# Two mixtures of experts: an earlier router, eight weight places, and weight addresses read without range tests

## The edit

In the first mixture all 8 fixed weight sets are loaded at the start into 8 places (three new ones in tiles that are idle there), and no place is loaded twice by SyncE. In the second, batch 0's router steps and scatter come some 4 to 5 attention steps sooner; tiles that lay in the way of the weight loads move elsewhere, so that those start sooner; batch 1's logits, ranks and slots are placed between the product groups of batch 0; the reading of the 31 addresses has no range tests; and the output is stored in 4 pieces instead of 2.

```diff
-    W_RING = 5
+    W_RING = 8
...
-        pack += [SC[:].rearrange("p s k -> p (s k)")[:, s * PACK0:(s + 1) * PACK0] for s in range(W_RING - 3)]
+        pack += [SC[:].rearrange("p s k -> p (s k)")[:, s * PACK0:(s + 1) * PACK0] for s in range(2)]
+        pack += [VBD[:].rearrange("p b c k -> p (b c k)")[:, s * PACK0:(s + 1) * PACK0] for s in range(2)]
+        pack += [PTC[:].rearrange("p c k -> p (c k)")[:, 0:PACK0]]
...
-        SM = HA
+        SM = [v[:, s * 512:(s + 1) * 512] for v in (YT[:], XNS[:].rearrange("p u d -> p (u d)")) for s in range(2)]
...
-        YS = sc_flat[:, 1024:2048].rearrange("p (s k) -> p s k", s=2)
+        YS = OT
...
-        SQ_AT = 45
+        SQ_AT = 41
...
-            for i in range(W_RING, E0):
-                sp.wait_ge(b_yo, i - W_RING + 1)
-                sp.dma_start(pack[i % W_RING], t["L0_ffn_packed"][i]).then_inc(b_w[i % W_RING], 16)
...
                 if 8 <= r < 13:
                     experts_in(2 * (r - 8), 2 * (r - 8) + 2, 0)
+                if r == 13:
+                    experts_in(19, 27, 1)
 
             sp.wait_ge(d_hi, 3 * NG)
             sp.wait_ge(d_lo, 3 * NG)
-            experts_in(10, 18, 1)
-            sp.wait_ge(d_tp, NQ)
-            experts_in(22, 27, 2)
+            experts_in(10, 19, 2)
             sp.wait_ge(d_y, NQ)
             experts_in(27, E1, 3)
-            sp.wait_ge(d_yt, NU)
-            experts_in(18, 22, 0)
...
-                if G == NG1 - 2:
+                if G == NG1 // 2:
                     blocks_in(1)
...
-                if r == 3 * NG - 4:
+                if r == 3 * NG - 5:
                     square_roots(0)
...
             pool.wait_ge(e_fz, 16 * NB)
-            dispatch(0, range(0, 10))
+            dispatch(0)
             square_roots(1)
-            dispatch(0, range(10, TPB * TOPK))
-            dispatch(1, range(0, TPB * TOPK))
+            dispatch(1)
             gather(0)
             gather(1)
...
+                if r == 3 * NG - 3:
+                    pe.wait_ge(s_xt, 4 * NB + 1)
+                if r == 3 * NG - 1:
+                    pe.wait_ge(e_r, CONST1 + 1)
...
-                if q == NQ - 9:
-                    pe.wait_ge(d_t, 2 * 3 * NG - 1)
+                if q == SQ_AT + 6:
+                    pe.wait_ge(d_t, 2 * (3 * NG - 5) + 1)
                     transpose_tokens(s_xr, 1, XR, (bank[1], None), [0])
-                if q == NQ - 7:
+                if q == SQ_AT + 9:
+                    pe.wait_ge(d_t, 2 * (3 * NG - 3) + 1)
                     logits(0)
-                if q == NQ - 4:
+                if q == SQ_AT + 14:
+                    pe.wait_ge(d_t, 2 * (3 * NG - 1) + 1)
                     ranks(0)
...
                 return nc.values_load_multi_w_load_instructions(where1[b][:, 0:NOVER1], engines=(mybir.EngineType.PE,),
-                                                                min_val=0, max_val=(E1 - 1) * PACK1)[1]
+                                                                min_val=0, max_val=(E1 - 1) * PACK1,
+                                                                skip_runtime_bounds_check_because=IN_RANGE)[1]
 
             where = where_loaded(0)
             pe.wait_ge(d_x1, NB)
             transpose_tokens(s_xr, 1, XR, (None, bank[0]), [1])
-            logits(1)
-            ranks(1)
...
                 blocks_transposed1(G0)
                 if b == 0:
+                    logits(1)
...
+                    if b == 0 and g == 0:
+                        ranks(1)
...
-                for part, step in (("top", NQ - 6), ("choice", NQ - 5), ("offsets", NQ - 3), ("slots", NQ - 2),
-                                   ("owners", NQ), ("weights", NQ + 1)):
-                    if q == step:
+                for part, step in (("top", 10), ("choice", 11), ("offsets", 15), ("slots", 16), ("owners", 18),
+                                   ("weights", 20)):
+                    if q == SQ_AT + step:
                         router(0)[part]()
...
-            for part in ("top", "choice", "offsets", "slots", "owners", "weights"):
-                router(1)[part]()
+            router1 = router(1)
+            router1["top"]()
+            router1["choice"]()
...
-                residual(b)
+                if b == 0:
+                    router1["offsets"]()
                 for g in range(NG1):
                     if g + 1 < NG1:
                         hidden1(2 * (G0 + g + 1))
                         hidden1(2 * (G0 + g + 1) + 1)
                     hidden_out1(G0 + g)
-            for b in range(NB):
-                dve.wait_ge(e_sm, 4 * (b + 1))
-                combine1(b)
+                    if b == 0 and g == 0:
+                        router1["slots"]()
+                    if b == 0 and g == 2:
+                        router1["owners"]()
+                    if g == 3:
+                        residual(b)
+            dve.wait_ge(e_sm, 4)
+            combine1(0)
+            router1["weights"]()
+            dve.wait_ge(e_sm, 8)
+            combine1(1)
```

More of the change, by code:

```diff
@@ L366, in flamingo_two_layers @@
         rank32 = sb("rank32", [P, TPB, E1])
-        rank_i, rank_of_64 = (XNS[:, i, 0:TPB * E1].bitcast(I32).rearrange("p (u e) -> p u e", e=E1) for i in range(2))
+        rank_i, rank_of_64 = (PTC[:].rearrange("p c k -> p (c k)")[:, 1024 + i * P:1024 + (i + 1) * P].bitcast(I32)
+                              .rearrange("p (u e) -> p u e", e=E1) for i in range(2))
+        small = [vbd[:, 5 * 512 + i * E1:5 * 512 + (i + 1) * E1] for i in range(3 + NB)]
         e64 = sb("e64", [P, E1])
@@ L373, in flamingo_two_layers @@
         first1 = sb("first1", [P, E1])
-        at_static, at_over = (XNS[:, 2, i * E1:(i + 1) * E1] for i in range(2))
+        at_static, at_over = small[0:2]
         owner = PTA[0:1].rearrange("p u k -> p (u k)").rearrange("p (j e) -> p j e", e=E1)
-        owner1 = XNS[0:1, 3, 0:E1]
-        where1 = [XNS[0:1, 4 + b, 0:E1].bitcast(I32) for b in range(NB)]
+        owner1 = small[2][0:1]
+        where1 = [v[0:1].bitcast(I32) for v in small[3:]]
         slot1 = sb("slot1", [P, NT, TOPK], U32)
@@ L420, in flamingo_two_layers @@
         b_ex = sem("b_router_exp")
-        b_be = sem("b_before_loaded")
         b_fi = sem("b_rows_emptied_and_numbers_loaded")
@@ L427, in flamingo_two_layers @@
         b_xe = sem("b_blocks_transposed")
-        b_w = [sem(f"b_expert_loaded{s}") for s in range(W_RING)]
-        b_wo = [sem(f"b_expert_gathered{s}") for s in range(W_RING)]
+        b_w = [sem(f"b_experts_loaded{s}") for s in range(E0 // 2)]
+        b_wo = [sem(f"b_expert_gathered{s}") for s in range(NB0 - E0)]
         b_up = sem("b_up_products")
@@ L519, in flamingo_two_layers @@
         e_w, e_xs, e_yg = b_w[0:4], b_xs[0:4], (e_yg, b_wo[0:TPB])
-        GATHERED0 = ([0] * TPB, [16 * sum(m % W_RING == s for m in range(E0, NB0)) for s in range(TPB)])
-        LOADS0 = [16 * len(range(s, E0, W_RING)) for s in range(4)]
-        LOADS1 = 16
+        GATHERED0 = (0, 16)
+        LOADS0 = 16 * 2
+        LOADS1, LOADS = 16, (5, 1, 1, 1)
         LOGITS1 = (bank[1], bank[5])
@@ L539, in wait_rope_sum, with rows_in @@
                 eng.wait_ge(d_ts, r + 1 - NDVE)
+        def rows_in(ap):
+            return ap.rearrange("(t p) d -> p t d", p=P)
         def rows_of(b):
-            return t["x"][b].rearrange("(t p) d -> p t d", p=P)
+            return rows_in(t["x"][b])
         block = ctx.enter_context(nc.Block())
@@ L574, in _ @@
             for dst, src in ((wg0[:], t["L0_ffn_Wg"]), (bg0[:], t["L0_ffn_bg"].partition_broadcast(P)),
-                             (rev0[:], t["c_rev"].partition_broadcast(P))):
+                             (rev0[:], t["c_rev"].partition_broadcast(P)), (before_f[:], t["c_before"])):
                 sp.dma_start(dst, src).then_inc(s_rl, 16)
-            sp.dma_start(before_f[:], t["c_before"]).then_inc(b_be, 16)
             sp.dma_start(XNS[:, :, P:ROW0], t["c_numbers"]).then_inc(b_fi, 16)
@@ L580, in _ @@
             for s in range(W_RING):
-                sp.dma_start(pack[s], t["L0_ffn_packed"][s]).then_inc(b_w[s], 16)
+                sp.dma_start(pack[s], t["L0_ffn_packed"][s]).then_inc(b_w[s // 2], 16)
             for dst, src in ((head_cols[:], t["c_head_cols"]), (repeat_ctx[:], t["c_repeat_ctx"]),
@@ L664, in _ @@
             for G in range(NB * NG1):
-                if G == NG1 - 2:
+                if G == NG1 // 2:
                     blocks_in(1)
                 rows_stored(G)
-            for b in range(NB):
[L670 to L673, removed]
+            for u in range(0, NT, 2):
+                b, i = u // TPB, u % TPB
+                sp.wait_ge(s_xu, NT * 4 + TOPK * (u + 2))
+                sp.dma_start(rows_in(out[b])[:, i:i + 2, :], X[:, u:u + 2, :]).then_inc(s_st1, 16)
+            sp.wait_ge(s_st1, 16 * NT // 2)
         SETUP_W, SETUP_ROWS = 16 * 4, 16 * 6
@@ L730, in _ @@
```

(43 more changed lines are left out.)

## The computation

```python
def _L0_ffn_ref(x, Wg, bg, W1, b1, W2, b2):
    gate_scores = jax.nn.softmax(jnp.einsum('btd,de->bte', x, Wg) + bg, axis=-1)
    top1_idx = jnp.argmax(gate_scores, axis=-1)
    ...
    h = jax.nn.silu(jnp.einsum('btd,edh->bteh', x, W1) + b1)
    o = jnp.einsum('bteh,ehd->bted', h, W2) + b2
    ...

def _L1_ffn_ref(x, ...):
    ...
    x = x + (y @ proj_w + proj_b)                      # y: the windowed attention
    h2 = _rmsnorm(x, ffn_norm_w).reshape(Bx * Tx, Dx)
    glogits = h2 @ gate_w + gate_b
    topv, topi = jax.lax.top_k(glogits, TOPK)          # 4 of 32
    gw = jax.nn.softmax(topv, axis=-1)
    ...                                                # per expert e:
        ug = h2 @ wu
        acc = acc + ce[:, None] * (silu(g) * u @ wd)
    return x + y2
```

## Where the time went without the edit

| | us |
|---|---|
| median of 3 runs | 513.81 (511.57 to 514.5) |
| profiled execution, its own time | 512.48 |
| its span in the trace | 510.7 |
| PE busy | 348.0 (68%) |
| DVE busy | 295.0 (58%) |
| ACT busy | 212.8 (42%) |
| POOL busy | 209.0 (41%) |

### Profiler output for the unedited kernel

The page is one execution under the profiler, slowest core; times in us unless marked ns, Lnnn a source line. Parts: engine busy times, 40 slices in busy tenths (PEclk is TensorE's granted clock), DMA queues, the critical chain, the costliest instruction groups (busy, mean ns, idle before and its releaser), DMA issues.

```text
span 510.7 us, 8384 instructions
## 1 busy us (share of the span) xinstructions
PE 348.0 (68%) x2683; PEld 300.9 (59%) x2683; DVE 295.0 (58%) x966; ACT 212.8 (42%) x592; POOL 209.0 (41%) x216
## 2 busy tenths in 40 slices
PE   3740877189988726988888898898625992499300
PEld 2640777157987625878888788898513661266200
DVE  4651111359958699897888878868509431133522
ACT  1220443034425125767777677676402441144100
POOL 3018667350003173644544446420772720740272
PEclk9955899669989869999999999998955997599755
DMA  4811575550040042124441222241534227121211
GB/s 119 328 58 44 154 230 199 190 186 2 14 126 1 0 98 58 42 58 113 121 120 42 59 67 70 46 129 39 166 133 175 94 84 228 46 78 64 93 48 45
DMA packets 30419, 50.63 MB, mean 99 GB/s; under 512 B 6740, under 2 KB 19407, under 8 KB 30297
## 3 DMA queue, kind: packets, MB, share of 16 engines
q1 hardware_dynamic: 25956, 40.29, 26.2%
q0 software_dynamic: 3888, 9.59, 6.0%
q10 hardware_dynamic: 533, 0.22, 0.2%
HBM read 33.81 MB, written 13.55 MB: 93 GB/s over the span
## 4 chain that ended last, share of the span: by engine, by line
PE 38%; DVE 22%; issue 17%; DMA 8%; POOL 8%; ACT 4%; POOLq 0%; SPq 0%; ACTq 0%; DVEq 0%
PE mid L1277 7%; DVE BIG L1793 4%; DVE BIG L1936 3%; PE bank L1037 3%; PE top L1297 3%; PE top L1147 3%; DVE BIG L1789 2%; POOL xs_dram L835 2%; PE bank L1253 2%; DVE nm L1941 2%; PE mid L1120 1%; POOL W2L L844 1%; PE top L1286 1%; PE top L1188 1%; PE mid L1121 1%
## 5 line engine op out<-in xcount | busy, mean ns | idle before, releaser
L1475 ACT ACTIVATE BIG<-BIG,nm 128x256 f32<-128x256 f32 (+1 forms) x128 | 60.7, 476 | 24.2 <-DVE nm L1941 24.2
L1147 PE MATMUL top<-BIG,PTC 128*128 128x64 f32 x448 | 58.6, 272 | 11.8 <-DVE BIG L1976 7.5
L1147 PEld LDWEIGHTS top<-BIG,PTC 128*128 128x128 f32 x448 | 55.7, 194 | 14.2 <-ACT PTC L1465 10.2
L1936 DVE CUSTOM_DVE_ANT_0 BIG<-mid,own_head 128x256 f32<-128x256 f32 (+1 forms) x128 | 44.6, 385 | 22.1 <-PE mid L1121 21.7
L835 POOL DMA_INDIRECT xs_dram<-XR,slot x32 | 32.6, 1019 | 39.8 <-issue 29.2
L800 POOL TENSOR_TENSOR BIG<-BIG 128x512 f32<-128x512 f32 x21 | 26.7, 1273 | 31.4 <-DVE BIG L1793 27.2
L1277 PE MATMUL mid<-BIG,VBD 128*64 (+1 forms) x256 | 34.6, 417 | 4.4 <-ACT VBD L1510 4.4
L2002 DVE TENSOR_TENSOR PTC<-mid,PTC 128x256 f32<-128x256 f32 x32 | 13.5, 424 | 36.6 <-ACT PTC L1516 36.5
L1121 PE MATMUL mid<-HL,HH 128*128 128x256 f32 (+1 forms) x128 | 34.2, 289 | 0.0
L693 POOL TENSOR_SCALAR ve<-mv 128x4 f32<-128x4 f32 x8 | 1.9, 233 | 78.0 <-DVE mv L1553 77.8
L805 POOL TENSOR_TENSOR W2H<-BIG,HH 128x512 fp32r<-128x512 f32 x16 | 20.4, 1276 | 31.5 <-ACT HH L1429 31.5
(11 more groups left out here) (322 smaller groups left out, 965.4 us busy)
## 6 DMA issues: line engine op xcount, KB each, us to landing
BIG<-in_L_ffn_packed_dram SPq DMA_DIRECT2D x8, 578.0 KB, 8.4
ys_dram<-W SPq DMA_DIRECT2D x16, 256.0 KB, 2.0
VTH<-HH SPq DMA_DIRECT2D x16, 128.0 KB, 2.3
VTH<-W2H SPq DMA_DIRECT2D x16, 128.0 KB, 2.3
VTL<-HH SPq DMA_DIRECT2D x16, 128.0 KB, 2.3
VTL<-W2H SPq DMA_DIRECT2D x16, 128.0 KB, 2.4
BIG<-in_L_ffn_packed_dram SPq DMA_DIRECT2D x5, 384.0 KB, 3.6
BIG<-in_L_ffn_packed_dram SPq DMA_DIRECT2D x2, 960.0 KB, 6.0
```

The lines of the kernel that those rows point to most:

```text
L1147: mm = pe.matmul(o, PT[:, q % 2, (2 * hd + kb) * P:(2 * hd + kb + 1) * P], VS[:, b * TPB + i - 1 + kb, g * DH:(g + 1) * DH], start=(kb == ...
L1475: ins = act.activation(pr, pr, ACT.Exp, bias=nm[:, n % 2, i, hd:hd + 1], scale=DH ** -0.5, accum_out=lD[:, n % 2, i, hd:hd + 1])
L1936: ins = dve.tensor_tensor_reduce(SM[:, q % 4, at], bank[2 + q % 2][:, at], window[:, k0:256], 1.0, -3e38, ALU.add, ALU.max, mD[:, q % 4, h ...
```

## Forecast, written ahead of the run

The prediction took the kernel to be bound in two places by a chain of waits, not an engine. Its terms, 12 - 4 + 7.5 + 5 = 20.5 us, took 513.8 to about 493 us, 8 in 10 between 484 and 502.

## Timing with the edit

Run time went down by 4.0%.

| | before, us | after, us |
|---|---|---|
| median of 4 runs each, same chip | 514.15 (511.57 to 516.5) | 494.09 (490.81 to 497.82) |
| ratio after / before, 95% interval | | 0.9595 [0.9545, 0.9644] |
| profiled execution, its own time | 512.48 | 497.82 |
| its span in the trace | 510.7 | 496.0 |

The account below looks back on a forecast made before the run.

Parts of the forecast that it names:

- Batch 0's products sooner by 12 us, with TensorE as the limit: Second mixture, start: slots about 14 us sooner, TensorE then the limit, so first products come 12 us sooner, not 14.
- Batch 1's router between the products, 4 us of cost: Second mixture: batch 1's router, formerly hidden behind batch 0's scatter, now between VectorE's steps of the first groups, costs 4 us.
- The second reading, 7.5 us: Second mixture: the second reading of weight addresses, bare in the chain at 12.53 us, falls to 5, a gain of 7.5.
- The first mixture, 5 us: First mixture: eight places remove the 5.06 us wait for a sixth weight set, gathers start three blocks sooner; gain 5 us.
- The strongest way to the other side, 517 us: Both mixtures' attention and readings: cheap range tests, stretched attention, batch 1's scatter past the products; about 517 us; slower 0.02.

Follow-up runs that it names:

- the second trace: Profiled execution of the changed kernel run again, unaltered, on one chip with follow-up runs: median 490.39 us, 0.9551 of the kernel before; span 484.3 us.

## Review

### Why the prediction's total held and its steps only in part

The main cause of the 20 us is the range tests on the 31 weight addresses that TensorE reads before the products of each batch. Put back alone into the changed kernel, they took it from 490.4 to 511.1 us, 0.65% below the kernel before; left out alone of the kernel before, they took it from 517.0 to 504.8. The prediction said 493 us, from four terms that add up to 20.5; the median is 494.09. The sum came out near because terms that were too large stood beside terms that were too small, which is luck; the two traces of the changed kernel lie on either side of it, 14.7 and 26.4 us shorter than the trace before.

- **Batch 0's products sooner by 12 us, with TensorE as the limit.** This step failed. The prediction took 14 us for the slots (five attention steps of 2.9 us) and let TensorE, with 5 us of reading and batch 1's transposes and logits, come last. The slots do come five steps sooner (the first two of the router's steps seven). But in the profiled execution after the change they came only 2.7 us sooner, counted from the attention's first division by its sums, and the first block transposes 2.9; in the second trace 8.6 and 10.3. Two things took the rest:
  - The attention that carries the earlier router grew from 156.7 us to 166.5 in one trace and 159.1 in the other. Of that, 2.4 us go with the router at a like granted clock (0.97 late in the attention before and in the second trace), and 7.4 more stand in the first trace, where the clock was 0.87 there. Moved tiles and earlier weight loads don't stretch it: at a like clock it took 161.5 us in the changed kernel with the router at its old steps and 161.4 in the kernel before without the tests.
  - It is the scatter, its landing (4.34 us) and the load of the blocks (3.88 us) that come last: TensorE waits 0.8 us for them, and batch 1's logits, which the prediction put ahead of the blocks, come behind their first transposes in the changed program. The scatter's pace is GpSimd's, 16 issues, most of them 1.28 us apart before and after.

  That the earlier steps do matter is shown: with batch 0's router at its old steps the blocks came 18.7 us behind the attention instead of 9.4. Less what the attention gains by that, the earlier steps are worth 4 to 7 us; the median was 500.6 us, 10.2 more.
- **Batch 1's router between the products, 4 us of cost.** The cost was set too high, and what should have followed from it was wrong. The products of batch 0 took 40.8 us with it and 39.4 without, so 1.5 us. But its steps wait for the product groups, so batch 1's scatter begins at 396.1, 17.6 us after these products do. It lands at 418.8, just ahead of their end at 419.4, as the prediction had it; but the load of the blocks takes 4.0 us more. So the blocks don't wait for TensorE: TensorE waits 3.4 us (3.1 in the second trace) for that DMA. With batch 1's router in one piece ahead of the products that wait was 2.4 us, the bare reading, but batch 0's blocks came 5.8 us later.
- **The second reading, 7.5 us.** The mechanism was right, with a size off: without tests the reading takes 2.4 to 3.0 us, not the 5 that the prediction put there; with them 10.9 to 12.6. It is moreover hidden behind the wait for batch 1's blocks. The idle time of TensorE there fell from 12.6 us to 3.4, a gain of 9.2, less the 1.5 us that batch 0's products grew.
- **The first mixture, 5 us.** This held, and by the way that was forecast: its stretch fell from 43.8 us to 38.6 and 38.2, and rose to 44.0 with five places put back. GpSimd's first gather starts at 61.92 instead of 66.50 us, and the gathers then follow 2.63 us apart, as the later ones did before.
- **The terms don't add.** Left out alone of the kernel before, the tests were worth 12.2 us, since only the second reading stood bare; in the changed kernel they are worth 20.7, since the earlier scatter uncovers the first as well. Before, TensorE came to batch 0's blocks 0.17 us ahead of them, by way of the reading and batch 1's whole router, so the two paths had to be shortened together. And each part of the change that was undone alone, the tests, batch 0's earlier router (10.2), batch 1's split one (12.5) and the eight places (6 to 8), gave 6 to 21 us back by the medians, in sum some 50 and so far more than the 20 us of the whole. In the stretches that they act on, the traces show 15 to 16 us, 4 to 7, 3.6 to 3.9 and 5.4 to 5.8, some 30. What is left of the 50 goes with lower granted clocks in those runs, and its cause is open. What the 30 have above the 20 fits waits that an undone piece uncovers while another had hidden them, as the first reading with its tests hides 5.7 us of what the earlier scatter brings; not every such pair was measured.
- **The strongest way to the other side, 517 us,** wanted cheap range tests, a longer attention and a late scatter of batch 1. The attention did get longer, and batch 1's blocks, though not their scatter, came behind the products; the tests were not cheap, and that decided.

What a test costs can be read from the second reading where it stands bare. In the kernel before it took 12.53 us, and 2.96 with the tests left out alone: over 31 values that is 0.31 us a value. In the changed kernel it took 11.04 us with the tests put back, and 2.35 without them where batch 1's router stood in one piece: 0.28. The pages of the profile count two instructions a value fewer without the tests (8384 and 8260 in all, for two readings).
Left open: why the granted clock is lower from about 130 us on in some executions, in code that is the same (from 130 to 165 us 0.90 with the tests put back and with batch 1's router in one piece, 1.00 in both traces of the changed kernel). About 5 of the 20.7 us for the tests and about 9 of the 12.5 us for the undivided router stand in such stretches and are not explained by what those runs changed. The four stores of the output were not undone by themselves; the stretch behind batch 1's first blocks took 71.7 us before, and 73.2 and 70.5 in the two traces after.

### What to carry to other kernels

Idle time of an engine that the trace puts down to "issue" can be scalar work of its own: here run-time range tests took three quarters of it (12.53 us with them, 2.96 without), some 0.3 us a value, on the busiest engine and in the middle of the chain. Price a part of a change by undoing it alone in the whole, since waits that hide one another make the parts' gains neither equal to their gains alone nor additive. Compare the granted clock of the same stretch before a difference of a few us is given a cause.

### What the runs showed of the hardware

The changed kernel on one chip took 486.1 us at a granted clock of 0.886 over the span, and 493.1 at 0.870; on the first chip 490.8 at 0.880 and 497.8 at 0.861. Within one stretch of identical attention work its 423 matmuls took 51.69 us at 0.97 and 57.17 at 0.87. The Trainium skill, "TensorE: Matmul & The Clock Gate", Part 1 on the clock gate, gives the gate two levels, 1.2 and 2.4 GHz, by which a value such as 0.87 is a mean over a stretch. The rows agree in so far as no mean lies outside the two, the lowest being 0.50 and the highest 1.00 of full speed; no run here shows what sets the share of each in one execution rather than the next.
